# Local attention: inverse norms moved to ScalarE, one transposed copy moved to VectorE

## The chip, the cores and the metric

The kernel runs on one core of a Trainium2 chip. The metric is device time in microseconds (us) for one execution. The engines are named as the profile names them: PE is TensorE's matmul, PEld its weight load, DVE is VectorE, ACT is ScalarE, POOL is GpSimd, SP is SyncE, which issues the DMAs.

## The reference

The model is one adaLN block over an input of 4 x 1024 tokens with 128 channels: a global attention with 16 heads, then a feed-forward branch `_L0_ffn_ref` with two layers. Each of these layers is a local attention (8 heads of 64, windows of 64 keys) and a gated MLP. The change touches only the local attention, twice in the program:

```python
def l2norm(t):
    return t / jnp.clip(jnp.linalg.norm(t, axis=-1, keepdims=True), 1e-12)
...
q = l2norm(q) * qs
k = l2norm(k) * ksc
q, k = rotary_xpos(q, k)
o = local_attention(q, k, v)     # softmax over the window and the one before
x = x + o @ wo
```

So each token and head needs 1 / |q| and 1 / |k|: 16 inverse square roots per token.

## The kernel before

`add_local_attention` handles 32 tiles of 128 tokens per layer, one after the other: a prologue brings the first three tiles under way, then a hardware loop runs 8 times over a body that is written out for 4 tiles (x = 0 to 3). All five engines run programs of their own, in order, and meet only at semaphores. What one pass t of the body does on each engine, in the order of its code:

- **PE**: projects q, k and v of tile t+3 (`project_qk` L1075 to L1077, `project_v` L1083 to L1085), the scores of head group 0 of tile t+1 (`scores`, L1089 and L1093), transposes the probabilities of group 0 of tile t into the PSUM bank `ta_ps` (`turn_probs`, L1102), multiplies the earlier tile's output by `wo` (`product`, L1124), scores of group 1, transposes the probabilities of group 1 into `tb_ps` (L1102), transposes q of tile t+2 into `ta_ps` and k into `tb_ps` (`turn`, L1108), and last the outputs of tile t (`outputs`, L1118). The two banks are used twice in a pass: the transpose of k has to wait until the probabilities of group 1 have been copied out of `tb_ps` (semaphore `pt_copied[1]`).
- **ACT**: `exps` of group 0 (L1192, four heads), `take_oT` (L1225), `exps` of group 1, copies q and k out of PSUM (L1199), squares them (L1203), copies v (L1207), then four copies of transposes: probabilities of group 0 and of group 1 (`take_pT`, L1221), q (L1211) and k (L1216).
- **DVE**: adds the two halves of the rotation (`rotate`, L1285), `reciprocal` of the row sums of group 0 (L1304), multiplies k by its inverse norm (`normalise_k`, L1291), row maxima of group 0 (`maxima`, L1296, and its product with the inverse norm, L1300), `reciprocal` of group 1, adds the product to Z (L1310), splits the next tile into a high and a low part (`split_tile`: L1264, L1266), row maxima of group 1, sums the squares (`squares`: L1277, L1280), and multiplies by the cosine table (L1271).
- **POOL**: the inverse norms (`norms`, L1357) as one power of -0.5 over 128 x 16 values, divides the probabilities of group 0 and of group 1 by their sums (`normalise`, L1362), and multiplies by the sine table in two halves (`turn_sin`: L1369, L1370).
- **SP**: two DMAs per tile that shift v by 64 rows (L1055, L1056).

The inverse norms `r` are read by `normalise_k`, by the small product in `maxima` and as the scale of `exps`. The code of each engine sets its order; nothing reorders it.

Of the kernel before, what the change touches and what calls it, by code (L numbers as in the profile page):

```python
# [8 lines left out]
ALU = mybir.AluOpType  # L9
ACT = mybir.ActivationFunctionType  # L10
# [3 lines left out]
P = 128  # L14
# [6 lines left out]
LH, LD = 8, 64  # L21
# [948 lines left out]
def add_local_attention(nc, m, layer):  # L970
# [6 lines left out]
    NT, X = B * TILES, 4  # L977
# [3 lines left out]
    with ExitStack() as ctx:  # L981
        sb = lambda n, s, d=F32: ctx.enter_context(nc.sbuf_tensor(f"{n}_l{layer}", s, d))
        ps = lambda n, s=(P, CH): ctx.enter_context(nc.psum_tensor(f"{n}_l{layer}", list(s), F32))
        sem = ctx.enter_context(semaphores(nc, f"_l{layer}"))
# [5 lines left out]
        t2 = sb("t2", [P, 2, CH])  # L990
        sq = sb("sq", [P, 2, CH])
        ss = sb("ss", [P, 2 * LH])
        nhalf = sb("nhalf", [P, 2 * LH])
        r = sb("r", [P, X, 2 * LH])
        qT = sb("qT", [P, NP, P])
        kT = sb("kT", [P, NP, HALO + X * P])
# [6 lines left out]
        rs = sb("rs", [P, 2, NP])  # L1003
        pT = sb("pT", [P, 2, CH])
        oT = sb("oT", [P, NP, P])
        warm = sb("warm", [P, 1])
        qk_ps = ps("qk_ps", (P, 2, CH))
        s_ps = ps("s_ps", (P, 2, CH))
        v_ps, ta_ps, tb_ps, o_ps = ps("v_ps"), ps("ta_ps"), ps("tb_ps"), ps("o_ps")

        ready = sem("lready")
        zt_hi, zt_ready = sem("zt_hi"), sem("zt_ready")
        qk_ready, qk_copied, sq_ready, summed, ss_ready, r_ready = (
            sem("qk_ready"), sem("qk_copied"), sem("sq_ready"), sem("summed"), sem("ss_ready"), sem("r_ready"))
        cos_done, sin_done, turned, rot_ready = sem("cos_done"), sem("sin_done"), sem("turned"), sem("rot_ready")
        v_ready, v_copied = sem("v_ready"), sem("v_copied")
        v_shifted = [sem(f"v{x}_shifted") for x in range(X)]
# [168 lines left out]
        @block.scalar  # L1186
        def _(act):
            def exps(e, t, ring):
                act.wait_ge(nm_ready[e], t + 1)
                for q in range(NP):  # L1190
                    h = 2 * q + e
                    ins = act.activation(pb[:, e, q, :], s_ps[:, e, P * q:P * q + P], ACT.Exp,  # L1192
                                         bias=nm[:, e, q:q + 1], scale=r[:, ring, h:h + 1],
                                         accum_out=sums[:, e, q:q + 1])
                ins.then_inc(exp_done[e], 1)

            def copy_qk(count, ring):
                act.wait_ge(qk_ready, count)
                act.activation(qk[:, ring, :, :], qk_ps[:, :, :], ACT.Copy).then_inc(qk_copied, 1)  # L1199

            def square(count, ring):
                act.wait_ge(qk_copied, count)
                act.activation(sq[:, :, :], qk[:, ring, :, :], ACT.Square).then_inc(sq_ready, 1)  # L1203

            def take_v(count, x):
                act.wait_ge(v_ready, count)
                act.activation(v[:, x % X, :], v_ps[:, :], ACT.Copy).then_inc(v_copied, 1)  # L1207

            def take_qT(count):
                act.wait_ge(tq_ready, count)  # L1210
                act.activation(qT[:, :, :].rearrange("p q t -> p (q t)"), ta_ps[:, :], ACT.Copy).then_inc(qT_ready, 1)  # L1211

            def take_kT(count, x):
                act.wait_ge(tk_ready, count)
                at = HALO + P * (x % X)
                act.activation(kT[:, :, at:at + P], tb_ps[:, :].rearrange("p (q t) -> p q t", q=NP), ACT.Copy)\  # L1216
                   .then_inc(kT_ready, 1)

            def take_pT(e, t):
                act.wait_ge(pt_ready[e], t + 1)  # L1220
                act.activation(pT[:, e, :], (ta_ps, tb_ps)[e][:, :], ACT.Copy).then_inc(pt_copied[e], 1)  # L1221

            def take_oT(count):
                act.wait_ge(o_ready, count)
                act.activation(oT[:, :, :].rearrange("p q t -> p (q t)"), o_ps[:, :], ACT.Copy).then_inc(oT_ready, 1)  # L1225

            act.wait_ge(ready, 2)
            copy_qk(1, 0)
            square(1, 0)
            take_v(1, 0)  # L1230
            copy_qk(2, 1)
            take_v(2, 1)
            act.wait_ge(summed, 1)
            square(2, 1)
            take_qT(1)
            take_kT(1, 0)
            copy_qk(3, 0)
            take_v(3, 2)
            take_qT(2)
            take_kT(2, 1)  # L1240
            act.wait_ge(summed, 2)
            square(3, 0)
            act.activation(warm[:, :], nhalf[:, 0:1], ACT.Exp)
            with act.Fori(0, NIT) as it:
                for x in range(X):
                    t = it * X + x
                    exps(0, t, x)
                    take_oT(t + 1)
                    exps(1, t, x)
                    copy_qk(t + 4, (x + 1) % 2)  # L1250
                    act.wait_ge(summed, t + 3)
                    square(t + 4, (x + 1) % 2)
                    take_v(t + 4, x + 3)
                    take_pT(0, t)
                    take_pT(1, t)
                    take_qT(t + 3)
                    take_kT(t + 3, x + 2)
            take_oT(NT + 1)

        @block.vector  # L1260
        def _(dve):
# [32 lines left out]
            def maxima(e, t, ring):  # L1294
                dve.wait_ge(s_ready[e], t + 1)
                dve.tensor_reduce(mx[:, e, :], s_ps[:, e, :].rearrange("p (q w) -> p q w", q=NP), AX.X, ALU.max,  # L1296
                                  negate=True).then_inc(mx_done[e], 1)
                dve.wait_ge(mx_done[e], t + 1)
                rq = r[:, ring, 0:LH].rearrange("p (q a) -> p a q", a=2)[:, e, :]
                dve.tensor_tensor(nm[:, e, :], mx[:, e, :], rq, ALU.mult).then_inc(nm_ready[e], 1)  # L1300
# [11 lines left out]

            split_tile(0, 0, 1)
            split_tile(P, 1, 2)
            dve.memset(nhalf[:, :], -0.5)
            dve.memset(o_ps[:, :], 0.0)
            dve.memset(vs[0:64, 0, :], 0.0)
            dve.memset(kT[:, :, 0:HALO], 0.0).then_inc(ready, 1)
# [16 lines left out]
            with dve.Fori(0, NIT) as it:  # L1335
                for x in range(X):
                    t = it * X + x
                    rotate(t + 3, x % 2)
                    reciprocal(0, t)
                    normalise_k(x + 2, t + 3)  # L1340
                    maxima(0, t + 1, (x + 1) % X)
                    reciprocal(1, t)
                    add_to_z(zoff(it, x - 1), t)
                    split_tile(zoff(it, x + 4), x % 2, t + 5)
                    maxima(1, t + 1, (x + 1) % X)
                    if x == 2:
                        dve.tensor_copy(kT[:, :, 0:HALO], kT[:, :, X * P:X * P + HALO]).then_inc(halo, 1)
                    squares(t + 4)
                    turn_cos(tile_in_batch(it, x + 3), t + 4, (x + 1) % 2)
            add_to_z((B - 1) * ZW + (TILES - 1) * P, NT)  # L1350

        @block.gpsimd
        def _(pool):
            def norms(x, count):

                pool.wait_ge(ss_ready, count)
                pool.tensor_tensor(r[:, x % X, :], ss[:, :], nhalf[:, :], ALU.pow).then_inc(r_ready, 1)  # L1357

            def normalise(e, t):
                pool.wait_ge(rs_ready[e], t + 1)  # L1360
                p = pb[:, e, :, :]
                pool.tensor_tensor(p, p, rs[:, e, :].unsqueeze(2).broadcast_to([P, NP, P]), ALU.mult).then_inc(pn_ready[e], 1)  # L1362

            def turn_sin(T, ring):

                q = qk[:, ring, :, :].rearrange("p n (h d) -> p n h d", d=LD)
                o = t2[:, :, :].rearrange("p n (h d) -> p n h d", d=LD)
                lo, hi = slice(0, LD // 2), slice(LD // 2, LD)
                pool.tensor_tensor(o[:, :, :, lo], q[:, :, :, hi], table(1, T, lo), ALU.mult)  # L1369
                pool.tensor_tensor(o[:, :, :, hi], q[:, :, :, lo], table(1, T, hi), ALU.mult).then_inc(sin_done, 1)  # L1370


            pool.sem_inc(o_ready, 1)
            pool.sem_inc(ready, 1)
            pool.wait_ge(ready, 2)
            pool.wait_ge(qk_copied, 1)
            turn_sin(0, 0)
            norms(0, 1)
            pool.wait_ge(turned, 1)
            pool.wait_ge(qk_copied, 2)  # L1380
            turn_sin(1, 1)
            norms(1, 2)
            pool.wait_ge(turned, 2)
            pool.wait_ge(qk_copied, 3)
            turn_sin(2, 0)
            with pool.Fori(0, NIT) as it:
                for x in range(X):
                    t = it * X + x
                    norms(x + 2, t + 3)
                    normalise(0, t)  # L1390
                    normalise(1, t)
                    pool.wait_ge(qk_copied, t + 4)
                    pool.wait_ge(turned, t + 3)
                    turn_sin(tile_in_batch(it, x + 3), (x + 1) % 2)
# [245 lines left out]
```

## Time and profile before

| | us |
|---|---|
| median of 3 runs | 2700.0 (2695.8 to 2701.1) |
| the profiled execution, its own time | 2698.8 |
| its span, first to last instruction | 2697.1 |
| local attention, layer 1 loop: first to last of its 32 inverse norms | 1649.9 to 2033.1 |
| PE busy in the span | 2375.4 (88%) |
| DVE busy | 2076.0 (77%) |
| ACT busy | 1614.2 (60%) |
| POOL busy | 1449.4 (54%) |

The profile is of one execution. Its page shows first the busy time of each engine, then forty slices of the span, then the chain of work that ended last, and then groups of instructions by line. The first 1550 us are the global attention, which the change leaves as it is. The two local attention loops take about 395 us each of what is left. Busy shares of the whole span say little on a loop of this kind: what sets its time is the ring of waits that closes once per tile, and that is read from the timeline of a tile.

### The profile page before, as it was taken

What the parts mean: (1) busy time and instruction counts of PE and PEld (TensorE: products, weight loads), DVE (VectorE), ACT (ScalarE), POOL (GpSimd) and SP (SyncE); (2) the same over time, 40 slices, a digit from 0 to 9 for tenths busy, and PEclk for the clock granted to TensorE, in tenths of its full rate; (3) what the DMA queues carried; (4) which work ended last, traced back from release to release, by engine and by line L of the source; (5) the groups of instructions that cost most, each with busy time, mean ns of one, the idle gap of its engine ahead of it and who ended that gap; (6) DMA issues with size and microseconds to landing.
All of it is one profiled execution on the core that took longest, in us unless ns stands there. A gap on an engine that the chain in (4) does not pass through costs nothing. (4 is left out here: it accounts for less than half of the span.)

```text
span 2697.1 us, 50329 instructions
## 1 busy us (share of the span) xinstructions
PE 2375.4 (88%) x14875; PEld 1791.6 (66%) x14875; DVE 2076.0 (77%) x3297; ACT 1614.2 (60%) x3762; POOL 1449.4 (54%) x971
## 2 busy tenths in 40 slices
PE   5599999999999999999999947788887978888877
PEld 2377777777777777777777715666663556666634
DVE  4488888888888888888888856777776577777755
ACT  2266666666666666666666615767674267767732
POOL 3255555555555555555555536666663066666620
PEclk9599999999999999999999968988887978888879
DMA  4000000000000010000100020101000010100000
GB/s 151 26 18 22 29 22 29 22 29 22 29 22 29 22 33 23 28 29 22 30 21 30 22 86 20 24 19 23 20 19 12 0 24 20 23 19 22 21 8 31
DMA packets 53093, 74.18 MB, mean 28 GB/s; under 512 B 24426, under 2 KB 31516, under 8 KB 52484
## 3 DMA queue, kind: packets, MB, share of 16 engines
q1 hardware_dynamic: 53060, 73.78, 9.4%
q8 instruction: 16, 0.26, 0.0%
q14 instruction: 17, 0.14, 0.0%
HBM read 48.32 MB, written 6.55 MB: 20 GB/s over the span
## 5 line engine op out<-in xcount | busy, mean ns | idle before, releaser
L707 ACT ACTIVATE p<-st 128x512 f32<-128x512 f32 (+3 forms) x769 | 376.8, 490 | 469.2 <-PE st L585 382.7
L773 DVE TENSOR_REDUCE mxp<-sm 128x1 f32<-128x512 f32 (+3 forms) x780 | 405.0, 550 | 120.6 <-PE sm L566 98.2
L849 POOL TENSOR_TENSOR pl<-p,ph 128x512 fp32r<-128x512 f32 (+1 forms) x256 | 293.9, 1148 | 347.4 <-ACT ph L709 325.4
L789 DVE TENSOR_TENSOR pl<-p,ph 128x512 fp32r<-128x512 f32 (+3 forms) x512 | 418.4, 833 | 18.2 <-ACT ph L709 16.0
L709 ACT ACTIVATE ph<-st 128x512 fp32r<-128x512 f32 (+3 forms) x769 | 374.1, 486 | 0.0
L1357 POOL TENSOR_TENSOR r_l<-ss_l,nhalf_l 128x16 f32<-128x16 f32 x68 | 264.5, 3889 | 163.7 <-DVE ss_l L1280 163.4
L597 PE MATMUL po<-ph,vh 128*128 128x512 f32 (+3 forms) x769 | 312.3, 406 | 0.0
L864 POOL TENSOR_TENSOR ql<-qf,qh 96x512 fp32r<-96x512 f32 x132 | 183.1, 1387 | 206.3 <-ACT qh L698 206.3
L600 PE MATMUL po<-pl,vh 128*128 128x512 f32 (+3 forms) x769 | 273.5, 356 | 9.4 <-DVE pl L789 9.4
L563 PE MATMUL sm<-kh,qh 96*128 96x512 f32 (+3 forms) x780 | 272.0, 399 | 1.1 <-DVE mxp L773 1.1
L581 PE MATMUL st<-qh,kh 97*128 97x512 f32 (+3 forms) x769 | 267.8, 348 | 2.7 <-DMA qh<-mrow 2.7
L582 PE MATMUL st<-ql,kh 96*128 96x512 f32 (+3 forms) x769 | 268.6, 349 | 0.0
L583 PE MATMUL st<-qh,kl 96*128 96x512 f32 (+3 forms) x769 | 267.1, 347 | 0.0
L598 PE MATMUL po<-ph,vl 128*128 128x512 f32 (+3 forms) x769 | 264.9, 345 | 0.0
L858 POOL TENSOR_TENSOR qf<-qf,qt 32x512 f32<-32x512 f32 x132 | 180.4, 1367 | 98.6 <-DVE qf L756 84.2
L1192 ACT ACTIVATE pb_l<-s_ps_l,nm_l,r_l 128x128 f32<-128x128 f32 x512 | 228.9, 476 | 0.0
L1362 POOL TENSOR_TENSOR pb_l<-pb_l,rs_l 128x512 f32<-128x512 f32 x128 | 132.7, 1037 | 97.4 <-DVE rs_l L1304 97.4
L1291 DVE TENSOR_TENSOR t_l<-t_l,r_l 128x512 f32<-128x512 f32 x68 | 99.3, 1461 | 107.5 <-POOL r_l L1357 107.5
L600 PEld LDWEIGHTS po<-pl,vh 128*128 128x128 f32 x769 | 145.2, 189 | 47.8 <-DVE pl L789 29.4
L598 PEld LDWEIGHTS po<-ph,vl 128*128 128x128 f32 x769 | 146.3, 190 | 32.7 <-issue 15.3
L597 PEld LDWEIGHTS po<-ph,vh 128*128 128x128 f32 x769 | 147.9, 192 | 29.4 <-issue 15.3
L871 POOL TENSOR_TENSOR ot<-ou,rb 64x1024 f32<-64x1024 f32 x65 | 155.3, 2389 | 22.2 <-DMA rb<-denominators 11.3
(187 smaller groups left out, 5985.1 us busy)
## 6 DMA issues: line engine op xcount, KB each, us to landing
vs_l<-v_l SPq DMA_DIRECT2D x140, 128.0 KB, 2.3
wts<-split_weights SPq DMA_DIRECT2D x34, 512.0 KB, 3.7
rb<-denominators SPq DMA_DIRECT2D x64, 256.0 KB, 3.4
split_weights<-whl SPq DMA_DIRECT2D x2, 2048.0 KB, 7.0
wo<-in_wo_dram SPq DMA_DIRECT2D x34, 64.0 KB, 1.7
X<-in_xT_dram SPq DMA_DIRECT2D x1, 2048.0 KB
tab_of<-in_rot_dram SPq DMA_DIRECT2D x2, 1024.0 KB
out_dram<-X SPq DMA_DIRECT2D x4, 512.0 KB
```

Of the source, the lines that this page charges most:

```text
L563: mm = pe.matmul(out[:, 0:w], qh[slot][0:96, P * t:P * t + P], kh[slot][0:96, k0:k0 + w], start=True, stop=not diag)
L581: pe.matmul(out[:, 0:w], kh[slot][0:97, k], qh[slot][0:97, x], start=True, stop=False)
L582: pe.matmul(out[:, 0:w], kh[slot][0:96, k], ql[slot][0:96, x], start=False, stop=False)
L583: mm = pe.matmul(out[:, 0:w], kl[slot][0:96, k], qh[slot][0:96, x], start=False, stop=j < 4 * c)
L597: pe.matmul(out, hi, ph[:, s % 3, 0:w], start=(j == 0), stop=False)
L598: pe.matmul(out, lo, ph[:, s % 3, 0:w], start=False, stop=False)
L600: pe.matmul(out, hi, pl[:, s % 3, 0:w], start=False, stop=(j == 4 * c + 3)).then_inc(pv_done, 1)
L707: act.activation(p32[:, s % 3, 0:w], st[s % 2][:, 0:w], ACT.Exp)
L709: act.activation(ph[:, s % 3, 0:w], st[s % 2][:, 0:w], ACT.Exp).then_inc(pt_ready, 1)
L773: dve.tensor_reduce(mxp[:, par, p:p + 1], sm[p % 2][:, 0:PIECES[p][2]], AX.X, ALU.max).then_inc(mx_done, 1)
L789: dve.tensor_tensor(pl[:, s % 3, 0:w], p32[:, s % 3, 0:w], ph[:, s % 3, 0:w].bitcast(F32), ALU.subtract)\
L849: pool.tensor_tensor(pl[:, s % 3, 0:w], p32[:, s % 3, 0:w], ph[:, s % 3, 0:w].bitcast(F32), ALU.subtract)\
```

## The change

The inverse norms leave POOL. ACT computes them as exp(-0.5 ln s) in two small instructions, `Ln` of `ss` into a new tile `lg` and `Exp` of `lg` into `r`, with a semaphore between them. They stand right behind `exps` of group 0. One set of function tables that holds both functions is named ahead of the loop, and the small `Exp` that had loaded the table (`warm`) is gone. The copy of the transposed probabilities of group 1 leaves ACT and becomes a DVE copy behind the maxima of group 1. Three waits of ACT on `summed` are gone.

```diff
+            def norms(x, count):
+                act.wait_ge(ss_ready, count)
+                act.activation(lg[:, :], ss[:, :], ACT.Ln).then_inc(lg_ready, 1)
+                act.wait_ge(lg_ready, count)
+                act.activation(r[:, x % X, :], lg[:, :], ACT.Exp, scale=-0.5).then_inc(r_ready, 1)
...
-            def take_pT(e, t):
-                act.wait_ge(pt_ready[e], t + 1)
-                act.activation(pT[:, e, :], (ta_ps, tb_ps)[e][:, :], ACT.Copy).then_inc(pt_copied[e], 1)
+            def take_pT(t):
+                act.wait_ge(pt_ready[0], t + 1)
+                act.activation(pT[:, 0, :], ta_ps[:, :], ACT.Copy).then_inc(pt_copied[0], 1)
...
+            act.preload_act_table_set("natural_log_exp_and_others")
             act.wait_ge(ready, 2)
...
             take_v(2, 1)
-            act.wait_ge(summed, 1)
+            norms(0, 1)
             square(2, 1)
             take_qT(1)
             take_kT(1, 0)
+            norms(1, 2)
             copy_qk(3, 0)
...
-            act.activation(warm[:, :], nhalf[:, 0:1], ACT.Exp)
             with act.Fori(0, NIT) as it:
                 for x in range(X):
                     t = it * X + x
                     exps(0, t, x)
+                    norms(x + 2, t + 3)
                     take_oT(t + 1)
...
-                    act.wait_ge(summed, t + 3)
...
-                    take_pT(0, t)
-                    take_pT(1, t)
+                    take_pT(t)
...
                     maxima(1, t + 1, (x + 1) % X)
+                    dve.wait_ge(pt_ready[1], t + 1)
+                    dve.tensor_copy(pT[:, 1, :], tb_ps[:, :]).then_inc(pt_copied[1], 1)
...
-            def norms(x, count):
-                pool.wait_ge(ss_ready, count)
-                pool.tensor_tensor(r[:, x % X, :], ss[:, :], nhalf[:, :], ALU.pow).then_inc(r_ready, 1)
...
-                    norms(x + 2, t + 3)
                     normalise(0, t)
```

Three places show how the engines' own sequences change. First ACT in one tile of the loop body, before and now; `pb_l` are the probabilities, `s_ps_l` the scores, `ss_l` the sums of squares.

```order
L1192 ACTIVATE pb_l,sums_l<-s_ps_l,nm_l,r_l 128x128 x4
L1225 ACTIVATE oT_l<-o_ps_l 128x512
L1192 ACTIVATE pb_l,sums_l<-s_ps_l,nm_l,r_l 128x128 x4
L1198 REGISTER_ALU
L1199 ACTIVATE qk_l<-qk_ps_l 128x1024
L1203 ACTIVATE sq_l<-qk_l 128x1024
L1207 ACTIVATE v_l<-v_ps_l 128x512
L1221 ACTIVATE pT_l<-ta_ps_l 128x512
L1221 ACTIVATE pT_l<-tb_ps_l 128x512
L1211 ACTIVATE qT_l<-ta_ps_l 128x512
L1216 ACTIVATE kT_l<-tb_ps_l 128x4x128
```

```order
L1191 ACTIVATE pb_l,sums_l<-s_ps_l,nm_l,r_l 128x128 x4
L1206 ACTIVATE lg_l<-ss_l 128x16
L1208 ACTIVATE r_l<-lg_l 128x16
L1230 ACTIVATE oT_l<-o_ps_l 128x512
L1191 ACTIVATE pb_l,sums_l<-s_ps_l,nm_l,r_l 128x128 x4
L1197 REGISTER_ALU
L1198 ACTIVATE qk_l<-qk_ps_l 128x1024
L1202 ACTIVATE sq_l<-qk_l 128x1024
L1212 ACTIVATE v_l<-v_ps_l 128x512
L1226 ACTIVATE pT_l<-ta_ps_l 128x512
L1216 ACTIVATE qT_l<-ta_ps_l 128x512
L1221 ACTIVATE kT_l<-tb_ps_l 128x4x128
```

The two small instructions came in behind the first four exponentials, and the copy out of `tb_ps` ahead of the copy of q is gone. No load of a function table stands in the body.

Then DVE in one tile, from the split of the next tile to the cosine product, before and now (`zt_l` is the split tile, `mx_l` the maxima, `nm_l` their product with the inverse norms).

```order
L1266 TENSOR_TENSOR zt_l<-Z,zt_l 128x128
L1296 TENSOR_REDUCE mx_l<-s_ps_l 128x4
L1300 TENSOR_TENSOR nm_l<-mx_l,r_l 128x4
L1277 TENSOR_REDUCE ss_l<-sq_l 128x16
L1280 TENSOR_SCALAR ss_l<-ss_l 128x16
```

```order
L1270 TENSOR_TENSOR zt_l<-Z,zt_l 128x128
L1300 TENSOR_REDUCE mx_l<-s_ps_l 128x4
L1304 TENSOR_TENSOR nm_l<-mx_l,r_l 128x4
L1350 COPY pT_l<-tb_ps_l 128x512
L1281 TENSOR_REDUCE ss_l<-sq_l 128x16
L1284 TENSOR_SCALAR ss_l<-ss_l 128x16
```

The copy stands behind the split and the maxima and ahead of the sums of squares.

Last POOL in one tile, before and now.

```order
L1357 TENSOR_TENSOR r_l<-ss_l,nhalf_l 128x16
L1362 TENSOR_TENSOR pb_l<-pb_l,rs_l 128x512 x2
L1392 REGISTER_ALU
L1369 ISA
L1369 TENSOR_TENSOR t_l<-qk_l,tab_of 128x16x32
L1370 ISA
L1370 TENSOR_TENSOR t_l<-qk_l,tab_of 128x16x32
```

```order
L1362 TENSOR_TENSOR pb_l<-pb_l,rs_l 128x512 x2
L1389 REGISTER_ALU
L1369 ISA
L1369 TENSOR_TENSOR t_l<-qk_l,tab_of 128x16x32
L1370 ISA
L1370 TENSOR_TENSOR t_l<-qk_l,tab_of 128x16x32
```

The power is gone from the head of the tile; the rest stands as it stood.

## Rows read from the trace of the kernel before

**Rows 1.** Window view, loop 1: stretch, busy PE, PEld, DVE, ACT, POOL, granted clock, DMA

```profile
1650.00:2045.00 395.00, 328.71 (x3165) 256.84 (x3165) 305.22 (x489) 278.63 (x769) 268.55 (x160) 0.89 0.09 21
```

**Rows 2.** Timeline of POOL and DVE in one tile: start, us, engine, line, idle before

```profile
1662.52 3.96 POOL L1357 TENSOR_TENSOR r_l<-ss_l,nhalf_l 128x16 f32<-128x16 f32 x1 [2.78 <-DVE ss_l L1280]
...
1664.90 0.17 DVE L1304 RECIPROCAL rs_l<-sums_l 128x4 f32<-128x4 f32 x1
1666.45 1.03 POOL L1362 TENSOR_TENSOR pb_l<-pb_l,rs_l 128x512 f32<-128x512 f32 x1
1666.59 1.45 DVE L1291 TENSOR_TENSOR t_l<-t_l,r_l 128x512 f32<-128x512 f32 x1 [1.52 <-POOL r_l L1357]
1667.96 0.68 DVE L1296 TENSOR_REDUCE mx_l<-s_ps_l 128x4 f32<-128x512 f32 x1
1668.75 0.17 DVE L1304 RECIPROCAL rs_l<-sums_l 128x4 f32<-128x4 f32 x1
1669.00 1.04 POOL L1362 TENSOR_TENSOR pb_l<-pb_l,rs_l 128x512 f32<-128x512 f32 x1 [1.51 <-DVE rs_l L1304]
1669.99 1.27 POOL L1369 TENSOR_TENSOR t_l<-qk_l,tab_of 128x512 f32<-128x512 f32 x1
1671.21 1.28 POOL L1370 TENSOR_TENSOR t_l<-qk_l,tab_of 128x512 f32<-128x512 f32 x1
1671.38 1.26 DVE L1266 TENSOR_TENSOR zt_l<-Z,zt_l 128x128 fp32r<-128x128 f32 x1
1672.67 0.69 DVE L1296 TENSOR_REDUCE mx_l<-s_ps_l 128x4 f32<-128x512 f32 x1
1673.48 1.21 DVE L1277 TENSOR_REDUCE ss_l<-sq_l 128x16 f32<-128x1024 f32 x1
1674.97 3.87 POOL L1357 TENSOR_TENSOR r_l<-ss_l,nhalf_l 128x16 f32<-128x16 f32 x1 [2.48 <-DVE ss_l L1280]
```

**Rows 3.** First and last of the 32 powers of loop 1 (timeline)

```profile
1649.94 3.81 POOL L1357 TENSOR_TENSOR r_l<-ss_l,nhalf_l 128x16 f32<-128x16 f32 x1 [3.43 <-DVE ss_l L1280]
...
2033.11 3.87 POOL L1357 TENSOR_TENSOR r_l<-ss_l,nhalf_l 128x16 f32<-128x16 f32 x1 [2.69 <-DVE ss_l L1280]
```

**Rows 4.** Timeline of PE over the same tile and the next

```profile
1667.54 0.66 PE L1102 MATMUL ta_ps_l<-ident,pb_l 128*128 128x128 f32 x4 [1.95 <-POOL pb_l L1362]
...
1671.86 0.66 PE L1102 MATMUL tb_ps_l<-ident,pb_l 128*128 128x128 f32 x4
...
1673.21 0.66 PE L1108 MATMUL tb_ps_l<-ident,t_l 128*128 128x128 f32 x4 [0.25 <-ACT pT_l L1221]
...
1677.37 1.09 PE L1093 MATMUL s_ps_l<-kT_l,qT_l 64*64 64x128 f32 x16
1679.91 0.66 PE L1102 MATMUL ta_ps_l<-ident,pb_l 128*128 128x128 f32 x4 [1.44 <-POOL pb_l L1362]
...
1682.62 0.66 PE L1102 MATMUL tb_ps_l<-ident,pb_l 128*128 128x128 f32 x4
1683.12 0.60 PE L1108 MATMUL ta_ps_l<-ident,t_l 128*128 128x128 f32 x4
```

**Rows 5.** Groups by line and shape: count, then busy us and mean ns, then idle before

```profile
L1221 ACT ACTIVATE pT_l<-tb_ps_l 128x512 f32<-128x512 f32 x64 | 38.2, 597 | 175.8 <-PE tb_ps_l L1102 175.8
...
L1243 ACT ACTIVATE warm_l<-nhalf_l 128x1 f32<-128x1 f32 x2 | 0.4, 203 | 0.0
```

**Rows 6.** The copy from PSUM to SBUF on DVE, elsewhere in the program (groups by shape)

```profile
L144 DVE COPY wc<-comp 128x512 f32<-128x512 f32 x2 | 1.3, 686 | 5.2 <-PE comp L121 5.2
```

**Rows 7.** Timeline of layer 1's prologue: DVE, and ACT at its end

```profile
1634.05 1.67 DVE L1291 TENSOR_TENSOR t_l<-t_l,r_l 128x512 f32<-128x512 f32 x1 [2.88 <-POOL r_l L1357]
...
1643.71 1.66 DVE L1291 TENSOR_TENSOR t_l<-t_l,r_l 128x512 f32<-128x512 f32 x1 [2.87 <-POOL r_l L1357]
...
1648.17 1.28 ACT L1243 ACT_TABLE_LOAD   x1
1649.47 0.20 ACT L1243 ACTIVATE warm_l<-nhalf_l 128x1 f32<-128x1 f32 x1
```

More of the change, by code:

```diff
@@ L992, in add_local_attention @@
         ss = sb("ss", [P, 2 * LH])
-        nhalf = sb("nhalf", [P, 2 * LH])
+        lg = sb("lg", [P, 2 * LH])
         r = sb("r", [P, X, 2 * LH])
@@ L1005, in add_local_attention @@
         oT = sb("oT", [P, NP, P])
-        warm = sb("warm", [P, 1])
         qk_ps = ps("qk_ps", (P, 2, CH))
@@ L1012, in add_local_attention @@
         zt_hi, zt_ready = sem("zt_hi"), sem("zt_ready")
-        qk_ready, qk_copied, sq_ready, summed, ss_ready, r_ready = (
-            sem("qk_ready"), sem("qk_copied"), sem("sq_ready"), sem("summed"), sem("ss_ready"), sem("r_ready"))
+        qk_ready, qk_copied, sq_ready, summed, ss_ready, lg_ready, r_ready = (
+            sem("qk_ready"), sem("qk_copied"), sem("sq_ready"), sem("summed"), sem("ss_ready"), sem("lg_ready"), sem("r_ready"))
         cos_done, sin_done, turned, rot_ready = sem("cos_done"), sem("sin_done"), sem("turned"), sem("rot_ready")
@@ L1240, in _ @@
             take_kT(2, 1)
-            act.wait_ge(summed, 2)
             square(3, 0)
-            act.activation(warm[:, :], nhalf[:, 0:1], ACT.Exp)
             with act.Fori(0, NIT) as it:
@@ L1314, in _ @@
             split_tile(P, 1, 2)
-            dve.memset(nhalf[:, :], -0.5)
             dve.memset(o_ps[:, :], 0.0)
@@ L1377, in _ @@
             turn_sin(0, 0)
-            norms(0, 1)
             pool.wait_ge(turned, 1)
@@ L1381, in _ @@
             turn_sin(1, 1)
-            norms(1, 2)
             pool.wait_ge(turned, 2)
```

## The prediction

> **What bounds the kernel now.** The change lives in the two local attention loops, so I read one of them, and first the window view of its 395 us: PE is busy for 329, DVE 305, ACT 279, POOL 269 us, at a mean granted clock of 0.89 [rows 1]. No engine is full, so a ring of waits sets the pace. The powers tell its period: 32 of them, the first at 1649.94 and the last at 2033.11, so 383.17 / 31 = 12.36 us per tile [rows 3].
>
> The timeline of one tile shows the ring [rows 2]. The power starts at 1662.52 and takes 3.96. POOL's first `normalise` starts at 1666.45; DVE's `normalise_k` waited 1.52 us for the same power, starts at 1666.59, and takes 1.45. It ends 0.56 us after `normalise` ends (1667.48): the two don't run side by side. Then maxima 0 (1667.96), reciprocal 1 (1668.75), `normalise` 1 (1669.00), the two sine halves (1669.99 and 1671.21, to 1672.49). DVE's split instruction takes 1.26 for 128 values and ends 0.15 after the second half: held by POOL again. Then maxima 1 (1672.67), sums of squares (1673.48), and the next power at 1674.97: 12.45 us round. PE and ACT are beside this ring. PE waits 1.95 us for `normalise` 0 [rows 4], and ACT waits 175.8 us in 64 tiles, 2.7 each, for the transpose that it copies as `pT` of group 1 [rows 5].
>
> **The power goes.** It costs 3.93 us of the ring (1662.52 to 1666.45). In its place, between the sums and `normalise` 0, DVE's own work now comes: the row of 1664.90 shows its reciprocal 0 2.38 us after the power's start, with cosine product and rotation done [rows 2]. So this edit alone shortens the ring by 3.93 - 2.38 = 1.55 us, plus what `normalise_k` loses of its 1.45, since it can start straight behind reciprocal 0, about 0.1 ahead of POOL. It then takes near 0.6 (0.56 was its remainder after POOL let go), and POOL's `normalise` waits that long.
>
> The Trainium skill (SBUF — State Buffer, "Who interferes with whom") says that a VectorE instruction with two SBUF inputs and a GpSimd one that reads SBUF exclude each other, and that the first to issue keeps the pair. By that the two change places as I have them; if they went by another order, `normalise_k` would keep 1.45 and VectorE's ring below would be 0.9 longer, which is still not the longest.
>
> **The two small instructions on ACT.** The nearest row is the `Exp` of one column, 0.203 us [rows 5]; 16 columns can't be much more. Two of them with a wait between are 0.45 to 0.6, I take 0.5. ACT gives up a copy of 0.597 for it, so its load stays. Behind the first exponentials it finds the sums finished (1674.9 against exponentials that end later), so ACT doesn't wait; queued behind are `take_oT` and the second exponentials, 0.5 later, and nobody is at the end of that. Cost on the ring: 0. If the cover went, it would be 0.5. The table holds both functions and no load stands in the loop.
>
> **The copy on DVE.** A DVE copy of 128x512 from PSUM took 0.686 elsewhere [rows 6]. It can't be below 0.6, and if it waited for both sine halves it would be some 2.5 more; they are over when the split ends, so 0.69. Its place is the point. ACT stood waiting for the transpose and copied it at once; PE then waited only 0.25 us before it turned k [rows 4]. DVE comes to it only after the product, both held split instructions and maxima 1. Until then PE can't turn k, and behind that turn are queued the outputs of the tile, the next q, k, v projection and scores 0, which maxima 0 of the next tile needs. So a new ring closes, through PE:
>
> - maxima 0 to `normalise` 1: 1667.96 to 1669.00, 1.04
> - `normalise` 1 and both sine halves: to 1672.49, 3.49
> - rest of the split: to 1672.67, 0.18
> - maxima 1: to 1673.48, 0.81 [all rows 2]
> - the copy, 0.69 [rows 6]
> - PE from turning k to the end of scores 0: 1673.21 to 1677.37 + 1.09, 5.25 [rows 4]
> - two handovers of about 0.05: 0.10
>
> Sum 11.56 us. VectorE's own ring is shorter: the first five terms (6.21), sums to where the power started (1.49), 2.38 to reciprocal 0, 0.1, and 0.6 for `normalise_k`: 10.8. So at full clock the loop would run at about 11.6, against 12.36.
>
> **The clock.** The 5.25 us were at 2.4 GHz. In rows 4 the stretch from the transpose of group 0 to that of group 1 took 4.32 us (1667.54 to 1671.86) behind an idle wait of 1.95, and 2.71 (1679.91 to 1682.62) behind one of 1.44. The first ran largely at the 1.2 GHz level: 1.61 us more. Before, this fell on work that the ring doesn't contain. Now look at PE's wait for the copy. With reciprocal 0 at time 0 and `normalise` 0 held for 0.6, the transposes start at 1.75, and that of q ends 3.81 later (1679.91 to 1683.12 + 0.60), at 5.56. The copy ends 1.49 + 2.38 = 3.87 before the next reciprocal 0, at 11.56 - 3.87 = 7.69. PE idles 2.1 us: longer than the 1.95. And what comes behind the idle time is the 5.25 us on the new ring. With 1.61 more the ring is 13.17, and by the same working PE idles no less, so the state holds itself up. I take nine tiles in ten so: 11.56 + 0.9 x 1.61 = 13.0.
>
> **Prologue.** DVE waits 2.88 and 2.87 us for the power in each layer's prologue [rows 7]. With 0.5 on ACT beside a rotation of 1.2 both waits go, in part given to PE's chain behind; and ACT's table load and small `Exp` (1648.17 to 1649.67) leave the path to the first exponential. Bounds per layer: 4.0 (one wait and half the rest) and 7.2 (all); I take 5.5, 11 us for two layers. The Trainium skill (ScalarE: Activation LUTs, "What ACT_TABLE_LOAD costs") adds 1.38 us of draining to each load. Here the next instruction starts 0.02 us behind the load [rows 7], so the row speaks against it; with it the result would be 2.8 us lower.
>
> **Sum.** 64 tiles x (13.0 - 12.36) = +41 us, less 11: +30. Against the profiled execution's 2698.8 that is 2729, and the median of the runs lies 1.2 above it: 2730.
>
> **Rivals.**
> 1. The clock stays up. PE idle time is only 0.15 above the row that fell, and 0.65 above the one that didn't; a few tenths less, from a faster split say, and the ring stays at 11.6: 64 x -0.76 - 11 = -60, 2640. Its condition is a wait for the copy well under 1.95 us. Against it: the idle time grows by itself once it has fallen.
> 2. The clock falls in half of the tiles: 12.4, +3 - 11, 2692.
> 3. The low level lasts over more than one stretch (all of the 5.25 and the transposes too). Ring 13.65: 64 x 1.29 - 11 = +72, 2772. Rows 1 speak against it in the kernel before, 0.89 being one short low stretch a tile.
> 4. The change isn't what it says: `Ln` and `Exp` would each load a table, 2 x 1.28 a tile on ACT. The instruction order shows one load ahead of the loop; chance 0.01.
>
> **How the numbers follow.** Forecast (slower, 2700 to 2785) 0.54; rival 1 0.27 (2625 to 2660); rival 2 0.10; rival 3 0.08; rest 0.01. A measurement of this kernel tells 0.2%, 5.4 us, from no change. Faster: rival 1 and half of rival 2, 0.32. Same: most of the rest of rival 2 and the low edge of the forecast, 0.08. Slower: 0.60. The range for 8 in 10 has to take in rival 1's centre, so it runs from 2632 to 2785.
>
> **What would show it.** Right: no power on POOL; DVE's `normalise_k` near 0.6 and POOL's first `normalise` near 1.6; PE's largest wait is that of the transpose of k for DVE's copy, 2.1 us or more; the projections behind it take some 1.6 times (4.32 / 2.71) what they take now; maxima 0 waits for scores 0; the ring is near 13. Wrong: that wait is under 1.7, the projections keep their length and the ring is 11.6 or less; or PE's wait stays with `normalise` 0. If maxima 0 doesn't wait for PE at all, the new ring isn't the one that closes.

## The result and the profile after

Slower by half of what was forecast: 2713.51 us (median of 4 runs, 2712.31 to 2716.22) against 2698.57 (4 runs, 2695.78 to 2701.06), ratio 1.0057, 95% interval 1.0040 to 1.0074, so +14.9 us (0.6%) where +30 stood in the sum. The profiled execution took 2714.39 us with a mean granted clock of 0.927.

Window view of the first local loop, as in [rows 1]:

```profile
1650.00:2045.00 395.00, 314.03 (x3061) 250.28 (x3092) 300.69 (x507) 262.71 (x777) 153.20 (x125) 0.90 0.09 21
```

POOL lost 115 us of work in this loop and the loop still got longer. The mean granted clock, 0.90 here and 0.89 in [rows 1], hardly moved: what matters below is where the low stretches fall. The view of the lines over the same stretch has the prices of the moved operations (columns: instruction and count, busy us and mean ns of one, idle us before them and who ended it):

```profile
L1362 POOL TENSOR_TENSOR pb_l<-pb_l,rs_l 128x512 f32<-128x512 f32 x62 | 77.1, 1244 | 241.8 <-DVE rs_l L1308 241.8
L1295 DVE TENSOR_TENSOR t_l<-t_l,r_l 128x512 f32<-128x512 f32 x31 | 22.3, 719 | 0.2
L1350 DVE COPY pT_l<-tb_ps_l 128x512 f32<-128x512 f32 x31 | 21.2, 684 | 0.2 <-PE tb_ps_l L1101 0.2
L1206 ACT ACTIVATE lg_l<-ss_l 128x16 f32<-128x16 f32 x31 | 7.1, 228 | 0.0
L1208 ACT ACTIVATE r_l<-lg_l 128x16 f32<-128x16 f32 x31 | 6.7, 216 | 1.0
```

`Ln` and `Exp` cost 0.44 us of ACT (forecast 0.5), the copy 0.68 (0.69). `normalise_k` (L1295) fell from 1.45 to 0.72 (near 0.6). The copy hardly ever waits for PE's transpose (0.2 us in 31 tiles): it is VectorE that comes late. The waits between engines over both layers (columns: who waits, for whom, us in total, times, longest):

```profile
POOL pb_l L1362 <- DVE rs_l L1308: 496.9, 128, 7.7
...
PE tb_ps_l L1107 <- DVE pT_l L1350: 154.1, 63, 2.6
```

PE's wait for `normalise` 0 [rows 4] is replaced by that for the copy: 154.1 / 63 = 2.45 us each (forecast 2.1). PE's timeline has two neighbouring tiles, and the start of a third. The first is a fast one, at full clock (2.4 GHz) throughout; the second I call low, as a stretch of it runs at the 1.2 GHz level:

```profile
1707.30 0.66 PE L1107 MATMUL tb_ps_l<-ident,t_l 128*128 128x128 f32 x4 [2.58 <-DVE pT_l L1350]
...
1708.96 0.50 PE L1074 MATMUL qk_ps_l<-wh_of,zt_l 128*128 128x512 f32 x1
...
1711.47 1.09 PE L1092 MATMUL s_ps_l<-kT_l,qT_l 64*64 64x128 f32 x16 [0.16 <-issue]
...
1718.89 0.90 PE L1107 MATMUL tb_ps_l<-ident,t_l 128*128 128x128 f32 x4 [2.20 <-DVE pT_l L1350]
...
1721.62 0.80 PE L1074 MATMUL qk_ps_l<-wh_of,zt_l 128*128 128x512 f32 x1
1722.22 0.56 PE L1075 MATMUL qk_ps_l<-wl_of,zt_l 128*128 128x512 f32 x1
1722.62 0.39 PE L1076 MATMUL qk_ps_l<-wh_of,zt_l 128*128 128x512 f32 x1
...
1724.56 1.09 PE L1092 MATMUL s_ps_l<-kT_l,qT_l 64*64 64x128 f32 x16 [0.16 <-issue]
...
1731.97 0.66 PE L1107 MATMUL tb_ps_l<-ident,t_l 128*128 128x128 f32 x4 [2.58 <-DVE pT_l L1350]
...
1732.86 0.44 PE L1117 MATMUL o_ps_l<-pT_l,vs_l 128*64 128x64 f32 x4
```

From turning k to the end of scores 0: 1707.30 to 1712.56 is 5.26 us (forecast 5.25), 1718.89 to 1725.65 is 6.76, 1.50 more (forecast 1.61). The same two tiles on DVE and POOL:

```profile
1711.15 0.69 DVE L1295 TENSOR_TENSOR t_l<-t_l,r_l 128x512 f32<-128x512 f32 x1
1711.28 1.46 POOL L1362 TENSOR_TENSOR pb_l<-pb_l,rs_l 128x512 f32<-128x512 f32 x1 [5.71 <-DVE rs_l L1308]
1712.61 0.69 DVE L1300 TENSOR_REDUCE mx_l<-s_ps_l 128x4 f32<-128x512 f32 x1 [0.77 <-PE s_ps_l L1092]
...
1716.06 1.25 DVE L1270 TENSOR_TENSOR zt_l<-Z,zt_l 128x128 fp32r<-128x128 f32 x1
1717.34 0.69 DVE L1300 TENSOR_REDUCE mx_l<-s_ps_l 128x4 f32<-128x512 f32 x1
...
1718.15 0.68 DVE L1350 COPY pT_l<-tb_ps_l 128x512 f32<-128x512 f32 x1
...
1725.70 0.69 DVE L1300 TENSOR_REDUCE mx_l<-s_ps_l 128x4 f32<-128x512 f32 x1 [2.36 <-PE s_ps_l L1092]
...
1731.23 0.69 DVE L1350 COPY pT_l<-tb_ps_l 128x512 f32<-128x512 f32 x1
```

This is the forecast ring: copy, PE from turning k to scores 0, maxima 0, POOL's `normalise` 1 and sine halves, the split that they hold (L1270), maxima 1, copy. Maxima 0 waits for scores 0 in every tile, 0.77 us in one kind and 2.36 in the other. `normalise_k` issues 0.13 before POOL's `normalise`, keeps its 0.69, and POOL's takes 1.46; in [rows 2] it was the other way round, 1.03 and 1.45. By the rule of the Trainium skill (SBUF — State Buffer, "Who interferes with whom"), that the first to issue keeps the pair, this is what should come, and the trace agrees.

The copies give the pace. The first of layer 1 starts at 1654.93 and the 32nd at 2048.14: 393.21 / 31 = 12.68 us. In layer 2 it is 12.66. Taken one by one they are of two kinds: 17 of the 62 distances lie between 11.56 and 11.63, the other 45 near 13.1 (12.88 to 13.13, and 12.48 for the first of layer 1).

### The profile page after: what moved, and what is told of

It is laid out like the page before. It is cut to its first block and busy times, and to the rows that moved or that the text cites. A ratio compares the mean times of both kernels' runs of the same rounds, so it can differ in the third digit from the quotient of the medians.

```text
span 2712.6 us, 50243 instructions
## 1 busy us (share of the span) xinstructions
PE 2352.6 (87%) x14809; PEld 1782.9 (66%) x14875; DVE 2085.9 (77%) x3359; ACT 1599.0 (59%) x3832; POOL 1210.7 (45%) x903
## 5 line engine op out<-in xcount | busy, mean ns | idle before, releaser
L1362 POOL TENSOR_TENSOR pb_l<-pb_l,rs_l 128x512 f32<-128x512 f32 x128 | 159.1, 1243 | 496.9 <-DVE rs_l L1308 496.9
L1107 PE MATMUL tb_ps_l<-ident,t_l 128*128 128x128 f32 x272 | 47.7, 301 | 154.1 <-DVE pT_l L1350 154.1
L1300 DVE TENSOR_REDUCE mx_l<-s_ps_l 128x4 f32<-128x512 f32 x132 | 91.3, 691 | 116.6 <-PE s_ps_l L1092 114.6
```

## Experiments

Diffs are against the changed kernel, unless said, and show the lines that matter. The kernel before was run again beside each group, at 2699.92, 2697.37 and 2696.11 us; ratios are to that. The changed kernel was not run again, so a difference to its 2713.51 can be off by some 3 us.

**Each half alone.** The norms on ACT, with both copies left there:

```diff
-            def take_pT(t):
+            def take_pT(e, t):
...
-                    take_pT(t)
+                    take_pT(0, t)
+                    take_pT(1, t)
...
-                    dve.wait_ge(pt_ready[1], t + 1)
-                    dve.tensor_copy(pT[:, 1, :], tb_ps[:, :]).then_inc(pt_copied[1], 1)
```

> Inverse norms on ScalarE as in the change, but ScalarE keeps the copy of group 1. Theory (the copy on VectorE closes a ring through TensorE; the norms alone only take the power out of the old ring): VectorE's ring is left, 12.36 - 1.55 and what normalise_k loses, 10.5 to 11.0 us a tile; 64 x -1.6 and a prologue as in the changed kernel (-12) give 2585 (2570 to 2620). Rival (VectorE is simply short of time and the ring through TensorE is incidental): without the 0.69 us copy a tile costs 12.68 - 0.69 = 12.0, so 2713 - 44 = 2669. Rival 2 (the norms bring nothing, the copy nothing either): 2700.

2590.06 us, ratio 0.9591 (0.9575 to 0.9607). And the copy on DVE in the kernel before, with the power left on POOL:

> Power stays on GpSimd, VectorE copies group 1. Theory: the copy adds 0.69 to the old ring (12.36 + 0.69 = 13.05, less what overlaps with a clock that falls elsewhere), 12.8 to 13.1 a tile, so 64 x 0.6 = +38: 2737 (2725 to 2750). TensorE waits about 2 us or more for the copy. Rival (the copy is hidden, since in the kernel before VectorE waits for the power anyway): 2698.

2741.21 us, ratio 1.0153 (1.0136 to 1.0170). The norms are worth -110 us, the copy costs +41, and together they are +15, 84 above the sum of the two. So the copy costs 41 us beside the slow power and 123 (2713.51 - 2590.06) beside the fast norms. In the trace of the second one PE waits for the copy up to 2.9 us.

**The copy one place earlier**, ahead of maxima 1, the same work in another order:

```diff
-                    maxima(1, t + 1, (x + 1) % X)
                     dve.wait_ge(pt_ready[1], t + 1)
                     dve.tensor_copy(pT[:, 1, :], tb_ps[:, :]).then_inc(pt_copied[1], 1)
+                    maxima(1, t + 1, (x + 1) % X)
```

> The changed kernel with the copy one place earlier on VectorE, ahead of the maxima of group 1. Theory: the part of the ring ahead of the copy loses maxima 1, 0.8 us, TensorE's wait falls from 2.57 to about 1.75, and the clock falls in fewer tiles: 11.1 a tile if it never falls, 11.9 if it does as often; 64 x -0.7 to -1.5 gives 2615 to 2668, I take 2640. Rival (VectorE short of time): the work is the same, so 2713.

2607.41 us, ratio 0.9656 (0.9640 to 0.9672): 8 us below the forecast range. PE's wait for the copy is at most 1.1 us, and the mean clock rises from 0.927 to 0.958:

```profile
PE tb_ps_l L1107 <- DVE pT_l L1349: 57.3, 64, 1.1
```

Every tile takes 10.8 to 11.2 us. One change of place takes 106 us off, with the same work on DVE. What the copy costs is set by its place in DVE's order, and not by its 0.69 us alone.

**A copy that nobody waits for.** The norms alone, and in the copy's place on DVE one of 128x512 from `s_ps`, whose output isn't used:

```diff
+        dup = sb("dup", [P, CH])
...
-                    dve.wait_ge(pt_ready[1], t + 1)
-                    dve.tensor_copy(pT[:, 1, :], tb_ps[:, :]).then_inc(pt_copied[1], 1)
+                    dve.tensor_copy(dup[:, :], s_ps[:, 1, :])
...
-                    take_pT(t)
+                    take_pT(0, t)
+                    take_pT(1, t)
```

> The norms-only kernel (2590) with a VectorE copy of the same size, PSUM to SBUF, in the place where the change has its copy, behind maxima 1, into a tile that nobody reads; ScalarE still copies group 1, so TensorE waits for nobody on VectorE. It measures the copy's own time on VectorE by itself. Theory (most of what the copy costs is TensorE's wait and what stands behind it): 10.4 + 0.69 = 11.1 a tile, 64 x 0.69 = +44, 2634. Rival (the time on VectorE is the cost): as slow as the changed kernel, 2713.

2652.83 us, ratio 0.9825 (0.9808 to 0.9841), 19 above the forecast. So a copy that PE doesn't depend on brings 63 of the 123 us between the norms alone and the whole change, 0.98 a tile for a copy of 0.69. That it is more than 0.69 goes with a clock that falls at another place (0.926 on the mean, 0.947 in the norms alone), on PE behind its wait for `normalise` 0:

```profile
1710.24 0.65 PE L1102 MATMUL ta_ps_l<-ident,pb_l 128*128 128x128 f32 x4 [1.81 <-POOL pb_l L1363]
1712.87 1.76 PE L1093 MATMUL s_ps_l<-kT_l,qT_l 64*64 64x128 f32 x16
```

Scores 1 take 1.76 us here and 1.09 in the tile beside it. How much of the 63 us is DVE's time and how much the clock was not separated. The other 61 us come with PE's dependence on the copy. Neither part is a fixed price: with the copy one place earlier DVE has the same work and PE the same dependence, and both together cost 17 us (2607.41 - 2590.06).

**The clock held up.** In PE's wait for the copy I put eight matmuls of constants whose output isn't used (`outputs` overwrites it), with the wait for `z_done` moved ahead of them:

```diff
+                    pe.wait_ge(z_done, t + 1)
+                    for _ in range(8):
+                        pe.matmul(o_ps[:, :], m.identb[:, :], m.lmask[:, 1, :], start=True, stop=True)
                     pe.wait_ge(pt_copied[1], t + 1)
                     turn(1, x % 2)
                     pe.wait_ge(v_shifted[x], 32 * it + 32)
-                    pe.wait_ge(z_done, t + 1)
```

> The changed kernel with eight 512-column matmuls of constants into the free output bank while TensorE waits for VectorE's copy (1.8 us of work that nobody reads; TensorE's outputs and everything else stay). Theory: the clock stays at 2.4 GHz behind the wait, the stretch from the transpose of k to maxima 0 takes 5.3 us in every tile and not 6.8 in three of four, and the tile 11.6: 64 x (11.6 - 12.68) = -69, 2644 (2640 to 2665). Rival (the 13.1 us tiles have another cause, such as the hold of the shared port by GpSimd): no gain, 2713, or slower by whatever the added matmuls delay.

2647.48 us, ratio 0.9810 (0.9793 to 0.9826), every tile 11.58 to 11.63 us but the first of each layer (12.45 and 11.92). More work on PE, 66 us less time. This is the ring at full clock, forecast 11.56: the granted clock from 1660 to 2000 us is 1.00, and 0.90 in the changed kernel. Then with four and with two of them:

> The changed kernel with four unread 512-column matmuls in PE's wait for the copy, half of the eight before. Eight took 1.7 us of the 2.6 us wait and every tile ran at 11.6 us; four take some 0.85 and leave about 1.7 idle. Theory (the share of tiles with a low clock follows from how long PE stands idle there, and 1.44 was short enough in the kernel before): nearly every tile 11.6, 2645 to 2655. Rival (the share has another cause, and half the filler leaves half of the low tiles): about 2680, tiles of both lengths in the trace.

> The same with two such matmuls, 0.4 us of work, which leave about 2.15 us idle. Theory (idle time decides, and my prediction's nine in ten came from taking the step as sharp at 1.95): still some low tiles, fewer than the 45 of 62 of the changed kernel, 2665 to 2705. Rival A (any work in the wait will do): 2647, as with eight. Rival B (the matmuls must fill most of the wait): 2713, as with none.

2647.95 us (ratio 0.9817, 0.9801 to 0.9833) and 2684.30 (0.9950, 0.9931 to 0.9969). The waits of PE that are left, of four and of two:

```profile
PE tb_ps_l L1107 <- DVE pT_l L1352: 83.4, 63, 1.4
```

```profile
PE tb_ps_l L1107 <- DVE pT_l L1352: 119.1, 64, 2.2
```

With four, all 62 distances are 11.57 to 11.63. With two, 22 of 62 are near 13.1, and with none 45. That is between the two rivals of the run with two, and against the one of the run with four: the more unread work stands in the wait, and the less of it PE is idle, the fewer tiles are low. The step is not sharp: with two of them, waits of 1.76 us left over stand ahead of fast tiles and of low ones.

**The kernel before, held up.** My prediction said that before the change the low clock fell on work that the ring doesn't contain. Six such matmuls in the wait of [rows 4] test it, against the kernel before:

```diff
+                    for _ in range(6):
+                        pe.matmul(ta_ps[:, :], m.identb[:, :], m.lmask[:, 1, :], start=True, stop=True)
                     pe.wait_ge(pn_ready[0], t + 1)
                     turn_probs(0)
```

> The kernel before with six unread 512-column matmuls in PE's wait for the first normalise (1.95 us in rows 4; they take 1.3). Theory (before, the low clock fell on work that the ring through the power doesn't contain, so that the changed kernel pays 1.5 us in a low tile for what cost nothing before): within 10 us of the kernel before, 2690 to 2702, at a higher granted clock. Rival (the low clock already cost time before, through the product and scores 1): maxima 1 comes up to 0.5 us a tile earlier, 2665 to 2680.

2675.00 us, ratio 0.9917 (0.9901 to 0.9934): the rival's range, so my theory missed. 21 us of the kernel before were the low clock. Its way into the ring stands in the waits, of the kernel before and of this one:

```profile
DVE Z L1310 <- PE o_ps_l L1124: 64.9, 65, 2.0
```

```profile
DVE Z L1312 <- PE o_ps_l L1124: 29.9, 64, 0.8
```

VectorE adds the product to Z ahead of the split, and waited for the product 1.0 us a tile, now 0.47. Where it comes earlier, the split's first instruction (a cast) gets ahead of the first sine half and isn't held. First the cast of the tile of [rows 2] in the kernel before, then a tile of this run:

```profile
1670.77 0.58 DVE L1264 CAST zt_l<-Z 128x128 fp32r x1
```

```profile
1682.86 0.59 DVE L1312 TENSOR_TENSOR Z<-Z,o_ps_l 64x128 f32 x2 [0.32 <-PE o_ps_l L1124]
1683.48 0.27 DVE L1266 CAST zt_l<-Z 128x128 fp32r x1
1683.62 1.27 POOL L1371 TENSOR_TENSOR t_l<-qk_l,tab_of 128x512 f32<-128x512 f32 x1
```

In such a tile the whole split ends 8.8 us behind the start of the power, in every other 10.0 to 10.4, and the tile takes 11.4 to 11.6 us, not 12.3 to 12.9. Of the 62 distances between powers, 10 are of the short kind in the kernel before and 30 here: 20 tiles more at 1.0 us each, which is the 21 us.

The run also shows that the length of one wait alone doesn't decide the clock. In the first loop of the kernel before, all 19 waits for `normalise` 0 of 1.71 us and more are followed by a low stretch, and none of the 12 of 1.65 and less. Here none is, although eight waits in that loop are 1.77 to 1.79 us (the transposes of group 1 start 2.72 behind those of group 0, not 4.32 as in [rows 4]):

```profile
1716.60 0.66 PE L1102 MATMUL ta_ps_l<-ident,pb_l 128*128 128x128 f32 x4 [1.78 <-POOL pb_l L1364]
...
1719.32 0.66 PE L1102 MATMUL tb_ps_l<-ident,pb_l 128*128 128x128 f32 x4
```

**The prologue alone.** The kernel before, with the first two norms of each layer made by `Ln` and `Exp` on ACT and the loop left as it was:

> The kernel before, with the norms of the two prologue tiles and the table load as in the change, and the loop as before (power on GpSimd, both copies on ScalarE). It measures the prologue term of the sum alone. Forecast term -11 us, bounds -8 to -14: 2689. The traces of the two kernels show the first exponential at 1649.6 and 1643.1, so I now expect -12 to -13: 2687. Rival (the loop takes back what the prologue gives, since its ring starts in another phase): 2700.

2688.96 us (5 runs), ratio 0.9970 (0.9956 to 0.9984): -8.4 us of 2697.37, less than the 12 to 13 that I then expected.

**A better kernel.** In the trace of the norms alone DVE waits 1.64 us for the product in many tiles, and behind that POOL holds a split instruction, 1.25 us for one that takes 0.29 unheld. So I moved the split ahead of the addition (it needs `zt`'s last reader done, hence the wait). Against the norms alone:

```diff
+                    dve.wait_ge(v_ready, t + 3)
+                    split_tile(zoff(it, x + 4), x % 2, t + 5)
                     add_to_z(zoff(it, x - 1), t)
-                    split_tile(zoff(it, x + 4), x % 2, t + 5)
```

> The norms-only kernel with VectorE's split of the next tile ahead of the addition to Z, where VectorE otherwise waits 1.64 us for TensorE's product; a wait on v_ready, long met, keeps the ring of split tiles safe. The split's second instruction then no longer waits for GpSimd's sine halves. Theory (VectorE's ring with GpSimd's hold bounds the norms-only kernel): about 1.0 less a tile, 9.4 to 9.8, 2526 to 2550, I take 2535. Rival (ScalarE, 9.0 us of instructions a tile, or TensorE is already the bound): within 10 us of 2590.

2541.58 us, ratio 0.9417 (0.9402 to 0.9433), the shortest of all. Half of the reason given for it missed: the split's second instruction is held no less, 1.16 us on the mean of the first loop against 0.80 in the norms alone. What went is DVE's wait for the product (us in total, times, longest), in the norms alone and here:

```profile
DVE Z L1315 <- PE o_ps_l L1123: 113.3, 66, 3.1
```

```profile
DVE Z L1315 <- PE o_ps_l L1123: 19.7, 31, 1.7
```

The same move in the changed kernel:

> The changed kernel with the same move of the split. Theory: the ring through the copy no longer holds the sine halves and the split: from maxima 0 by TensorE's product and scores 1, 2.9, maxima 1 0.81, copy 0.69, TensorE's 5.25, 9.9 in all; VectorE's own ring, 10.1 to 10.4, takes over; TensorE waits 0.6 us for the copy and its clock stays up. 64 x (10.3 - 12.68) = -152, 2561 (2545 to 2590). Rival (the copy costs its price wherever it stands and the low clock is not tied to the wait): the split's gain of 1.0 a tile alone, 2649.

2589.03 us, ratio 0.9591 (0.9575 to 0.9607), short of the forecast gain: -124 where -152 was expected. Most tiles take 10.6 to 10.9 where 10.3 was expected, PE waits for the copy 1.3 us on the mean and 1.6 at most (forecast 0.6), and three tiles of 11.9 to 12.1 are left. In this order of the split the copy on DVE costs 47 us over leaving it on ACT (2541.58).

## Why the prediction came out as it did

**Right, and shown:** the ring. The power's place on the path is taken by a ring through PE and the late copy; its length at full clock is 11.59 (11.56 forecast) and with the low clock 13.1 (13.17). The held-up runs show that these are one ring at two clocks, the early copy that its cause is the copy's place. Rival 3 (13.65) and rival 4 fall: one table load of 1.28 us stands ahead of the first loop, at 1619.31, and none in it.

**The step that failed:** "I take nine tiles in ten so: 11.56 + 0.9 x 1.61 = 13.0". The term that was mis-sized is the share of low tiles, 0.9: it is 45 of 62, 0.73, and a low tile is 1.5 us longer: 11.59 + 0.73 x 1.5 = 12.68. That is 0.32 a tile under the forecast, -20 us in 64 tiles, more than the whole miss of 16; the prologue, 2.6 short, goes the other way. Behind the share was a reason that is refuted in part, "by the same working PE idles no less, so the state holds itself up". The idle time is no less indeed, 2.56 to 2.59 us ahead of nearly every tile, of the fast ones as well (2.2 behind a fast tile), and that did not hold the state up: 16 of these waits stand ahead of fast tiles. What moves is where the low clock begins. In the low tile of 1718.89 the turn of k is itself slow (0.90) and full clock is back at 1722.62. In the next the turn takes 0.66, and the slow rows begin 0.9 us behind its start; in the third 1.3 behind, at 1746.42; the fourth (1758.20) has no slow row between its turn and its scores 0:

```profile
1745.09 0.66 PE L1107 MATMUL tb_ps_l<-ident,t_l 128*128 128x128 f32 x4 [2.58 <-DVE pT_l L1350]
...
1746.42 0.39 PE L1117 MATMUL o_ps_l<-pT_l,vs_l 128*64 128x64 f32 x4
...
1758.20 0.66 PE L1107 MATMUL tb_ps_l<-ident,t_l 128*128 128x128 f32 x4 [2.58 <-DVE pT_l L1350]
```

Eight such series stand in the first loop: the first has four low tiles, the others two or three, and each ends with a fast one. That the beginning drifts is read from the trace; what makes it drift was not tested and stays open. The kernel before does not show the share either: there every wait of 1.71 us and more in the first loop brought a low stretch, so its trace would have said all tiles. Two bounds, none and all, and a middle value would have been the honest form: rival 2, half of the tiles, was 21.5 us under the result, the forecast 16.5 over it.

**A reason that failed, without changing the sum:** "Before, this fell on work that the ring doesn't contain." It cost 21 us before, through the product and VectorE's addition. Since 12.36 was measured with that in it, the sum is untouched. But it makes rival 1 look too good: with the clock held up on both sides, the change brings 2675 to 2647, 28 us, where rival 1 had 60 against a kernel before at its low clock.

**Prologue:** -8.4 measured against -11, within its bounds of 8 to 14.4.

**The sum again, with what was measured:** layer 1 12.68 - 12.36 = 0.32 and layer 2 12.66 - 12.31 = 0.35, times 32 each, +21; less 8.4 is +13, against +14.9 measured.

## What to carry to other kernels

A copy handed from a waiting engine to a busy one is paid at its place in the order: ask what the engine does ahead of it, and who stands still meanwhile. Here a copy of 0.69 us in each of 64 tiles cost 123 us behind the maxima and 17 us one place earlier. When a change makes TensorE wait longer ahead of work that is on the ring, work out the ring at both clocks, give the share as a range from none to all, and look for an order that shortens the wait; and ask first whether the half that frees an engine isn't better alone.

## What the hardware showed unexpectedly

- TensorE's low clock can be kept away by work that nobody reads: four matmuls of 512 columns (one row of 1.03 us) in a wait of up to 2.6 took 66 us off the kernel, as much as eight did.
- With equal waits, 2.57 us, the low stretch begins between 0 and 1.5 us behind the end of the wait, later from tile to tile, until one tile has none.
- A wait of 1.77 us that follows six unread matmuls brought no low stretch in eight of eight; in the first loop of the kernel before, waits of 1.71 and more brought one in 19 of 19.
- Two small activations on ScalarE, 0.44 us, do what a power on GpSimd did in 3.87 [rows 2].
